# Backward blocks ordered by tile count, each block's norm, router and feed-forward moved into the backward passes

**Profile.** How to read it: one execution, slowest core, us unless ns; L and a number is a source line. 1 busy time by engine, 2 the same in 40 slices (tenths; PEclk the granted TensorE clock), 3 DMA queues, 4 the chain that set the end, 5 groups by cost and what they waited for, 6 DMA issues and landing times.

```text
span 5369.2 us, 69789 instructions
## 1 busy us (share of the span) xinstructions
PE 4608.2 (86%) x11928; PEld 2301.5 (43%) x11928; DVE 2955.3 (55%) x7614; ACT 2123.6 (40%) x4933; POOL 3190.6 (59%) x3338
## 2 busy tenths in 40 slices
PE   8999978877777777778876889889898899998899
PEld 4444444444444444444443333333333333333666
DVE  8999746666666666677435333333333333333552
ACT  3444444444444444444444333333333333332721
POOL 0000047777777777777776777777777777776000
PEclk9999989999999999998997555655555555555999
DMA  6333344444444444445545333333333333334000
GB/s 204 150 148 148 153 166 156 149 149 149 150 158 153 156 156 156 155 155 162 183 151 130 105 105 105 105 105 105 105 105 105 105 105 105 105 105 90 0 28 20
DMA packets 222829, 677.30 MB, mean 126 GB/s; under 512 B 59525, under 2 KB 90819, under 8 KB 197626
## 3 DMA queue, kind: packets, MB, share of 16 engines
q0 software_dynamic: 159264, 435.11, 28.8%
q1 hardware_dynamic: 63450, 241.12, 11.5%
HBM read 461.19 MB, written 214.80 MB: 126 GB/s over the span
## 4 chain that ended last, share of the span: by engine, by line
PE 35%; POOL 28%; DMA 17%; issue 12%; DVE 4%; POOLq 2%; DVEq 1%; ACT 1%; SPq 0%; ACTq 0%
PE bank L1182 17%; POOL g_mem L384 16%; DMA g_mem<-table_f,rows_i 12%; PE bank L1241 10%; POOL stage L384 10%; PE bank L1331 3%; PE bank L1318 3%; DMA g_mem<-table_b,rows_i 3%; DVE acc_mem L941 2%; POOL w_mem L384 1%; DMA stage<-table_b,rows_i 1%; DVE h_mem L754 1%; POOLq L376 1%; PE bank L1174 1%; ACT oh_mem L440 1%
## 5 line engine op out<-in xcount | busy, mean ns | idle before, releaser
L941 DVE TENSOR_TENSOR acc_mem<-bank,acc_mem 128x257 f32 x3318 | 1410.3, 425 | 2044.9 <-PE bank L1241 1780.8
L1241 PE MATMUL bank<-g_mem,oh_mem 128*128 128x257 f32 x4984 | 1878.5, 487 | 590.4 <-DMA g_mem<-table_f,rows_i 325.7
L384 POOL DMA_INDIRECT g_mem<-table_f,rows_i x1659 | 1616.0, 974 | 1139.1 <-issue 894.1
L1241 PEld LDWEIGHTS bank<-g_mem,oh_mem 128*128 128x128 f32 x4984 | 962.4, 225 | 1611.4 <-DVE acc_mem L941 931.5
L440 ACT ACTIVATE oh_mem<-iota_f,loc_f 128x128 f32<-128x128 f32 x3332 | 993.9, 387 | 1602.0 <-DVE loc_f L915 1602.0
L1182 PE MATMUL bank<-w_mem,xts 128*128 128x512 f32 x3136 | 1455.5, 604 | 13.6 <-ACT stage L457 7.2
L457 ACT ACTIVATE stage<-bank 128x512 f32<-128x512 f32 x784 | 461.2, 594 | 1294.4 <-PE bank L1182 1282.0
L384 POOL DMA_INDIRECT g_mem<-table_b,rows_i x833 | 789.4, 948 | 260.7 <-issue 198.9
L1241 PE MATMUL bank<-stage,oh_mem 128*128 128x257 f32 x1460 | 841.0, 679 | 66.1 <-DMA stage<-table_b,rows_i 19.8
L1182 PEld LDWEIGHTS bank<-w_mem,xts 128*128 128x128 f32 x3136 | 599.9, 194 | 582.1 <-issue 544.4
L384 POOL DMA_INDIRECT stage<-table_b,rows_i x730 | 692.0, 948 | 222.4 <-issue 215.1
(11 more groups left out here) (183 smaller groups left out, 1565.5 us busy)
## 6 DMA issues: line engine op xcount, KB each, us to landing
table_f<-stage SPq DMA_DIRECT2D x98, 1024.0 KB, 3.8
table_b<-stage SPq DMA_DIRECT2D x98, 1024.0 KB, 4.5
g_mem<-table_f,rows_i POOLq DMA_INDIRECT x1659, 2.8
g_mem<-table_b,rows_i POOLq DMA_INDIRECT x833, 2.7
stage<-table_b,rows_i POOLq DMA_INDIRECT x730, 2.8
out<-h_mem SPq DMA_DIRECT2D x48, 128.0 KB, 1.7
w_mem<-in_wf SPq DMA_DIRECT2D x4, 1024.0 KB, 12.5
w_mem<-in_wb SPq DMA_DIRECT2D x2, 2048.0 KB, 13.4
```

Of the source, the lines that this page charges most:

```text
L384: g.indirect_dma_start(rows[:, s, 0:D], None, table, bass.IndirectOffsetOnAxis(rows_i[:, half, t:t + 1], 0)).then_inc(done, 16)
L941: v.tensor_tensor(to, ring[t % 4][:, 0:D + 1], to, ALU.add).then_inc(S["added"], count)
L1241: te.matmul(ring[t % 4][:, 0:D + 1], onehot[:, half, s, :], rows[:, at, :], start=True, stop=True).then_inc(S["mm_done"], count)
```

**Starting point.**

| what | before |
|---|---|
| profiled execution / span | 5370.96 us / 5369.2 us |
| PE busy | 4608.2 us (86%) |
| DVE busy | 2955.3 us (55%) |
| ACT busy | 2123.6 us (40%) |
| POOL busy | 3190.6 us (59%) |
| backward gathers (833 + 730 and the few into w_mem), mean of one | 948 ns |
| VectorE's adds of a tile, 3318, mean of one | 425 ns |
| the chain that ended last | PE 35%, POOL 28%, DMA 17%, issue 12% |

**Task.**

```
n1  = layernorm(x)
deg_in, deg_out = edges that end in / leave each node
mf  = segment_sum((einsum('ni,rio->rno', n1, Wf)[etype, src] + bf) * (1/deg_in)[dst],  dst)
mb  = segment_sum((einsum('ni,rio->rno', n1, Wb)[etype, dst] + bb) * (1/deg_out)[src], src)
x   = x + 2 * (n1 @ loop_weight) + self_bias + mf + mb
n2  = layernorm(x)
w   = n2 @ wr + br                        # the router, one value a node
sel = the 3124 nodes of highest w         # top 3125, less the last
y   = gelu_tanh(n2 @ w1 + b1) @ w2 + b2   # 256 -> 1024 -> 256
out = x + n2 + (y * w where selected, else 0)
```

**Modification.** The number of tiles of each source block is counted ahead, and the blocks are ranked by it. The sorted keys are copied in that order, one window a block, in two forward passes of their own behind the sort; to make room, 20 of the row stages of the second sort run before the first forward pass. With the blocks in ascending order, at least one more block is complete behind each backward pass. In each backward pass but the first, VectorE folds and normalises the block that the pass before completed, a step behind each of tiles 1 to 12; TensorE transposes it behind tile 16, runs its router behind tile 18, and all its feed-forward products behind tile 23 (counted from 0). The last block and the selection are left for the end, and one multiply-add a block writes the result. The diff, cut to its core:

```diff
-    ROW_PASSES = 14
+    ROW_EARLY = 20
+    ROW_PASSES = 10
     MERGE_PASSES = 4
-    SPLIT = ROW_PASSES + 7 * MERGE_PASSES
+    SORTED = ROW_PASSES + 7 * MERGE_PASSES
+    SPLIT = SORTED + 2
+    MOST = (E + NB * PADS) // P
+    WINDOW = [MOST // (NB - k) for k in range(NB - 1)]
+    LAST_WINDOW = (MOST + 1) // 2
...
-    EARLY = 4
-    NORMS = 2 * CHUNK
-    assert (EARLY - 1) * NORMS + CHUNK == NB
+    NORM_AT = 11
+    TURN_LATE, ROUTE_AT, FEED_AT = 16, 18, 23
...
-                if r == 0:
-                    sp.dma_start(ends_i[0][0:EP, :], dst.rearrange("(p c) -> p c", c=EC)).then_inc(S["dst_in"], 16)
+            sp.dma_start(ends_i[0][0:EP, :], dst.rearrange("(p c) -> p c", c=EC)).then_inc(S["dst_in"], 16)
...
-            with act.Fori(PASSES, 2 * PASSES - 1) as i:
+            def finish_rank(k):
+
+                act.wait_ge(S["late_turned"], k + 1)
+                a_.activation(xts[:, 0, :, :].rearrange("p c n -> p (c n)"), ps_t[:, 0:KC * P], ACT.Copy).then_inc(S["late_xt"], 1)
+                for m in range(HC):
+                    act.wait_ge(S["hid_done"], HC * k + m + 1)
+                    a_.activation(hid[:, m, :], pj[m % 2][:, 0:P], ACT.Gelu_apprx_tanh,
+                                  bias=b1_sb[:, m:m + 1]).then_inc(S["hid_ready"], 1)
+
+            for half in range(2):
+                one_hots(PASSES + 1, half)
+            with act.Fori(PASSES + 1, 2 * PASSES - 1) as i:
+                finish_rank(i - PASSES - 1)
                 for half in range(2):
                     one_hots(i + 1, half)
...
+            for n in range(2 * ROW_EARLY):
+                row_half(n, skeys[:, 1, :])
...
+            def places(at, n):
+
+                dve.sem_inc(S["blocks_go"], 1)
+                _, values = nc.values_load_multi_w_load_instructions(
+                    order_i[0:1, at:at + n], engines=(mybir.EngineType.DVE,), min_val=0, max_val=MOST,
+                    skip_runtime_bounds_check_because="sums of tile counts, which are at most all tiles together")
+                return values
+
+            def copy_window(n):
+
+                size = WINDOW[n] if n < NB - 1 else LAST_WINDOW
+                from_, to = places(4 * min(n, NB), 2)
+                link(v.tensor_copy(loose_i[:, bass.ds(to, size)], loose_i[:, bass.ds(from_ + NATURAL, size)]))
...
+            prepare_ranks()
...
+            def windows(first):
+
+                def between(t):
+                    n = first + t
+                    if n <= NB:
+                        copy_window(n)
+                    elif n == NB + 1:
+                        end_windows()
+                    elif n < NB + 6:
+                        at = (n - NB - 2) * (KEYS // 4)
+                        v.tensor_copy(keys[:, PASSES * TILES + at:PASSES * TILES + at + KEYS // 4],
+                                      loose_i[:, at:at + KEYS // 4]).then_inc(S["windows"], 1)
+
+                return between
+
+            for a in range(2):
+                add_tiles(SORTED + a, windows(TILES * a), RING + a)
+            dve.wait_ge(S["windows"], 4)
...
-            def add_backward(i, tiles):
-
-                def bias_on_the_way(t):
-                    if t == SELF_AT:
-                        fold_bias(0, i - PASSES).then_inc(S["h_ready"], 1)
...
+            def finish_rank(k, blk, n):
+
+                hb = h[:, bass.ds(blk, 1), :].rearrange("p a d -> p (a d)")
+                sums = acc[:, bass.ds(blk, 1), :].rearrange("p a c -> p (a c)")
+                var1 = mv1[:, 1:2]
+                if n == 1:
+                    step(v.tensor_scalar(inv1, sums[:, D:D + 1], 1.0, None, ALU.max),
+                         v.tensor_scalar(has1, sums[:, D:D + 1], 1.0, None, ALU.min))
+                elif n == 2:
+                    step(v.reciprocal(inv1, inv1))
+                    step(v.tensor_tensor(inv1, inv1, has1, ALU.mult))
+                elif n == 3:
+                    step(v.scalar_tensor_tensor(out=hb, in0=sums[:, 0:D], scalar=inv1, in1=hb, op0=ALU.mult, op1=ALU.add))
+                elif n == 4:
+                    step(v.scalar_tensor_tensor(out=hb, in0=bias_bc[:, 0, :], scalar=has[:, 0, bass.ds(blk, 1)], in1=hb,
+                                                op0=ALU.mult, op1=ALU.add))
+                elif n == 5:
+                    step(v.scalar_tensor_tensor(out=hb, in0=bias_bc[:, 1, :], scalar=has1, in1=hb, op0=ALU.mult, op1=ALU.add))
+                elif n == 6:
+                    step(v.bn_stats(stats1, hb))
+                    step(v.bn_aggr(mv1, stats1))
+                elif n == 7:
+                    step(v.tensor_scalar(neg1, mv1[:, 0:1], -1.0, None, ALU.mult),
+                         v.tensor_scalar(var1, var1, 1.0, EPS, ALU.mult, ALU.add))
+                    step(v.tensor_scalar(tmp1.bitcast(I32), var1.bitcast(I32), 1, None, ALU.logical_shift_right))
+                    step(v.tensor_scalar(rstd1.bitcast(I32), tmp1.bitcast(I32), -1.0, float(0x5F3759DF), ALU.mult, ALU.add))
+                elif n < NORM_AT:
+                    step(v.tensor_tensor(tmp1, rstd1, rstd1, ALU.mult))
+                    step(v.tensor_tensor(tmp1, tmp1, var1, ALU.mult))
+                    step(v.tensor_scalar(tmp1, tmp1, -0.5, 1.5, ALU.mult, ALU.add))
+                    step(v.tensor_tensor(rstd1, rstd1, tmp1, ALU.mult))
+                elif n == NORM_AT:
+                    if not isinstance(k, int) or k > 0:
+                        dve.wait_ge(S["late_turned"], k)
+                    v.tensor_scalar(xh[:, 1, :], hb, neg1, rstd1, ALU.add, ALU.mult).then_inc(S["late_xh"], 1)
+                elif n == NORM_AT + 1:
+                    dve.wait_ge(S["late_xh"], k + 1)
+                    step(v.tensor_tensor(hb, hb, xh[:, 1, :], ALU.add))
+                    end_steps()
+
+            def keep_rank(k, blk):
+
+                dve.wait_ge(S["wt_done"], k + 1)
+                v.tensor_scalar(wts[:, bass.ds(blk, 1)], ps_s[:, bass.ds(k, 1)], br_sb[:, 0:1], 0.0, ALU.add, ALU.add).then_inc(S["y_kept"], 1)
+                dve.wait_ge(S["y_done"], k + 1)
+                v.tensor_tensor(acc[:, bass.ds(blk, 1), 0:D].rearrange("p a d -> p (a d)"), ps_y, bias_bc[:, 3, :],
+                                ALU.add).then_inc(S["y_kept"], 1)
+
+            def next_ranks(i):
+
+                v.tensor_copy(blk_i[0:1, 0, HALF:HALF + 2], order_b[0:1, bass.ds(i + 1 - PASSES, 2)]).then_inc(S["rank_next"], 1)
+
+            def add_backward(i, tiles, finishing=True, keeping=True):
+
+                for half in range(2):
+                    blocks = load_blocks(i, half, 2 if finishing and half == 0 else 0)
+                    if half == 0 and finishing:
+                        kept, ended = blocks[HALF:HALF + 2]
+                    for s in range(min(HALF, tiles - half * HALF)):
+                        t = half * HALF + s
+                        add_tile(i, t, blocks[s], TILES - t if t == tiles - 1 else 1)
+                        if finishing and t in (0, 1, 3):
+                            dve.wait_ge(S["added"], TILES * i + t + 5)
+                        if finishing and t == 0 and keeping:
+                            keep_rank(i - PASSES - 2, kept)
+                            dve.wait_ge(S["y_kept"], 2 * (i - PASSES))
+                        if finishing and t > 0:
+                            finish_rank(i - PASSES - 1, ended, t)
+                    stage_half(i + 1, half, 10 * (i + 1) + 5 * half)
+                    if half == 0:
+                        next_ranks(i)
+
+            dve.wait_ge(S["turned"], 2 * NB + 1)
+            add_backward(PASSES, TILES, False)
+            add_backward(PASSES + 1, TILES, True, False)
+            with dve.Fori(PASSES + 2, 2 * PASSES - 1) as i:
                 add_backward(i, TILES)
             add_backward(2 * PASSES - 1, ENDING)
...
-            fold_scales(1)
-            with dve.Fori(0, NB // CHUNK) as c:
-                rows = fold_sums(c)
-                step(*[fold_bias(1, c * CHUNK + b) for b in range(CHUNK)])
-                step(*[v.bn_stats(stats2[:, b, :], rows[b]) for b in range(CHUNK)])
-                step(*[v.bn_aggr(mv[:, b, :], stats2[:, b, :]) for b in range(CHUNK)])
-                step(v.tensor_copy(lt[:, 0:CHUNK], mv[:, 0:CHUNK, 1]))
-                finish_statistics(mv[:, 0:CHUNK, 0], lt[:, 0:CHUNK], mneg[:, bass.ds(c * CHUNK, CHUNK)],
...
+            keep_rank(NB - 2, kept)
+            for n in range(1, NORM_AT + 2):
+                finish_rank(NB - 1, ended, n)
...
-            def finish_blocks(g, seconds):
...
+            dve.wait_ge(S["y_done"], NB)
+            link(v.tensor_tensor(acc[:, bass.ds(ended, 1), 0:D].rearrange("p a d -> p (a d)"), ps_y, bias_bc[:, 3, :], ALU.add))
+            with dve.Fori(0, NB // CHUNK) as c:
+                for b in range(CHUNK):
+                    hb = h[:, bass.ds(c * CHUNK + b, 1), :].rearrange("p a d -> p (a d)")
```

(216 more changed lines are left out.)

100 lines of the change are left out of this document (45 added, 55 removed).

**Estimate beforehand.** The prediction took the backward passes to be bound by GpSimd's gathers, with work moved under them: 5373 - 315 (shorter end) + 30 (lost in passes) + 15 (window copies), about 5,105 us, range 5,040 to 5,250.

**After the run.** Run time went down by 5.8%.

The changed kernel takes 5063.43 us (median of four runs, 5062.81 to 5064.86) against 5373.55 us for the kernel before beside it: a ratio of 0.9423, 95% interval 0.9407 to 0.944, or 310 us less. It lies in the forecast range, 42 us under the forecast of 5,105 us.

What follows compares the result with a forecast made beforehand.

Steps and rivals of the forecast that it cites:

- The passes are bound by GpSimd's gathers: Backward passes: GpSimd starts one gather in 1.21 us, so a pass of 34 tiles lasts 41 us, 49 passes about 2,010 us.
- The gathers run on through the one piece of feed-forward products, 16 us at half clock, since there are 34 buffers: Backward passes: a block's products take TensorE about 16 us at half clock, 13 tiles, and with 34 buffers gathers continue.
- The pass stays near the gathers' pace, with 30 us lost: Backward passes: with the moved work added, the pass stays near the gathers' pace, some 30 us lost in all.
- VectorE's work (15 + 8 us a pass: Backward passes: six operations of about 0.45 us and some twenty small ones add about 8 us to VectorE's 15.
- Behind the last tile 105 us are left of 420: End of the kernel: 105 us remain behind the last tile in place of 420, a gain of 315.
- The last block's steps: Behind the last tile: the steps of the last block take about 25 us.
- the rounds with what prepares them: Behind the last tile: nine counting rounds, led by two operations of 0.92 us, take about 40 us.
- the multiply-adds and the stores behind them: End of the kernel: 49 multiply-adds of 0.48 us with the stores behind them take about 30 to 40 us.
- Copying the windows may cost 15 us: Copies of the sorted keys' windows: they may add 15 us to the kernel's time.
- The early stages: Early sort stages: they fit where VectorE stands idle from 642 us on.
- The way to the other side, a TensorE that stays at half clock: Backward passes: at half clock a pass is 55 us, 48 cost 670 us, time near 5,750 us; chance of slower 0.11.

**Why the prediction was right, and where its steps failed.**

**The main cause.** The change saves 310 us because some 312 us of folding, normalising, routing and feed-forward moved from behind the last backward gather into passes whose length the gathers set. The stretch behind that gather fell from 423.6 to 111.6 us, while the gathers themselves took 2084.6 us after 2083.7. Three variants show that the feed-forward products are free there: with seven eighths of them left out of the passes the kernel took 0.9411 of the kernel before, with all of them spread over nine tiles 0.9414, and in one piece behind tile 23, as in the change, 0.9423, with intervals that overlap. The first two, on one chip, took 2093.5 and 2093.7 us from the first gather to the last.

**"The passes are bound by GpSimd's gathers": right.** Four gathers fewer in each full pass alone gained only 65 us of the 235 that the gathers took. But with the products also cut to an eighth, or spread over nine tiles, the kernel took 4820 us (one run each), and from the first gather to the last 1850 us where the change takes 2084.6: 234 of the 235. The size was off: the prediction read 33 gathers in 40 us as one in 1.21 us, but windows count those cut at both ends, and in the order of time one starts every 1.25 us. A pass is 42.5 us, not 41, and all passes about 2,084 us, not 2,010; both kernels have this, so it dropped out of the difference. The Trainium skill (Perfetto Trace Analysis, DMA Instruction — SWDGE (GPSIMD)) says that the record of such a DMA ends when its descriptors are written, not when the data has landed. The trace agrees: 0.95 us for the record, 2.8 us from issue to landing.

**"The gathers run on through the one piece of feed-forward products, 16 us at half clock, since there are 34 buffers": they do, but it is not enough.** With the products done twice, a piece of 16 us, the gathers ran on through it and then stopped, for 6.7 us in one pass. The row numbers of a half pass are written when VectorE has added the same half of the pass before, so until the last tile of a pass is added GpSimd gets 17 tiles into the next pass and no further, whichever buffers are free. That stop did not cost the time, as TensorE waited for no gather in that run; VectorE and TensorE were behind. The kernel took 5396 us, 1.0022 of the kernel before: with a piece as long as the forecast reckoned, the whole gain was gone. That the piece is only 8.2 us in the change, at the full clock (8.6 in the mean), the forecast had not counted on, so its result owes something to luck.

**"The pass stays near the gathers' pace, with 30 us lost": right in kind, 30 us too much, and with far less room than the forecast thought.** The gathers took 0.9 us longer in all. But the forecast set VectorE's work (15 + 8 us a pass; the added part came to 5, 856 us after 650 in 40 passes) and TensorE's apart, as if each had the pass to itself. They take turns: VectorE's adds, steps and register loads hold TensorE back around the piece, and it waits while the piece runs. With four gathers fewer a pass came to 41.6 us and no lower, 1.1 to 1.4 us under the gathers' pace. With the products doubled the same chain makes 41.6 + 8.1 = 49.7 us, and 49.5 was measured. It is long because the products stand in one piece: spread over the tiles, with the same gathers left out, a pass goes to 37.5 us.

**"Behind the last tile 105 us are left of 420": right, 13 us too high.** Behind VectorE's add of the last tile 92.4 us are left of 411.4. The last block's steps took 11 us up to its router value, where 25 were forecast, since its products run beside the counting rounds; the rounds with what prepares them 37 for 40; the multiply-adds and the stores behind them 44 for 30 to 40. The last add itself comes 12 us later than before, as it waits for the piece of the last pass; counted from the last gather it is 111.6 of 423.6 us.

**"Copying the windows may cost 15 us": too much.** The first backward gather starts 4.3 us later, and that holds the window copies, the early sort stages, the ranking and the shorter sort passes together. The early stages went where VectorE had stood idle: it is busy 39.20 us of the 40 from 640 us on, where it was busy 1.97.

**The way to the other side, a TensorE that stays at half clock: did not come about.** The granted clock of the passes rose from 0.56 to 0.80, between the two levels of 1.2 and 2.4 GHz, and in one pass followed closely the piece (from 3121 us) ran at the upper one. The clock had risen ahead of that piece: it was 0.50 from 3109 to 3115 us, where TensorE caught up on tiles with hardly a wait from 3111 us on, and 1.00 from 3117 to 3139 us. Why it rises there is not shown: the kernel before has longer stretches without a listed wait, and at 0.50. TensorE there, in order of time, then the window around it:

```profile
3001.90 21.38 PE L1241 MATMUL bank<-g_mem,oh_mem 128*128 128x257 f32 x34
```
```profile
2990.00:3030.00 40.00, 38.17 (x65) 16.02 (x64) 15.33 (x46) 12.42 (x36) 30.25 (x33) 0.50 0.36 104
```

The Trainium skill (TensorE: Matmul & The Clock Gate, HAM oscillation — how this bites in real kernels) tells of a loop that falls back to the lower clock each time it waits for a DMA longer than its group of matmuls lasted. The passes before are not that case: from 2950 to 4650 us a wait for a gather is 1.0 us at the longest, where a tile's matmuls at the lower level take 1.2. The clock did not decide the time either: at 0.67 and 0.72, with products left out or spread, the ratio to the kernel before agreed with that at 0.80 within the intervals. What the piece would cost at half clock wasn't tried; the doubled products had that length at full clock.

**What to carry to other kernels.**

Work moved under a stage that something else paces is free up to that pace, so count the path of all engines together in one turn of the loop: two engines that take turns add up, even where neither is busy all the time. Here the room was 1.1 to 1.4 us of 42.5, and a piece twice as long lost the whole gain. Before a long piece goes into a loop, add it to the path of the engines that wait for one another; here spreading the piece cost nothing and left the room. An engine that is seen to stop need not be the one that sets the pace: with the products doubled the gathers stopped once a pass, and nothing waited for them.

**What was not expected.**

A long piece in a pass that had room by every engine's busy share (TensorE 83%, VectorE 50%, ScalarE 47% from 2950 to 4650 us) lay 1.1 to 1.4 us from the limit. ScalarE loads an activation table twice in each pass, 1.28 us each (92 times, 118 us, from 2930 to 4870 us), once ahead of the copy of the transposed block and once ahead of the Gelu. No run took these loads out, so what they cost isn't known.
